# Two-sided softmax attention: log-sums added to stored row tiles and transposed, in place of log-sums spread over the partitions

## The chip, the cores and the metric

One core of a Trainium2 chip runs the kernel. The metric is the device time of one launch in microseconds. Engines: TensorE (PE; PEld is its weight load), VectorE (DVE), ScalarE (ACT), GpSimd (POOL) and SyncE (SP), which only issues DMAs. Engines run their own programs in order and meet at semaphores.

## What is computed

Two images of 128 channels and 32 x 32 = 1024 tokens go through an attention block whose weights are normalised over rows and then over columns, and then through a mixture of 8 experts, 2 of them for each token:

```python
negC = jnp.einsum('bnd,bmd->bnm', q, k)
logm = jnp.log(1.0 / N + 1e-08).astype(x.dtype)
u = logm - jax.nn.logsumexp(negC, axis=-1)
vpot = logm - jax.nn.logsumexp(negC + u[..., None], axis=-2)
pi = jnp.exp(negC + u[..., None] + vpot[:, None, :])
out = jnp.einsum('bnm,bmd->bnd', pi, v)
...
x = x + _L0_conv_ref(_ln_c(x), L0_conv_W, L0_conv_b)
t = _to_tokens(x)
t = t + _L0_ffn_ref(_ln_t(t), L0_ffn_Wg, ...)
```

The kernel keeps the negated logits (k carries the sign), so that a minimum stands where a softmax has its maximum, and the exponential is taken with scale -1 and the minimum as bias.

## The kernel before

For each of the two batches there is a **row stage** and then a **column stage**, each of NT = 8 tiles of 128 x 1024 logits.

Row stage, tile i: TensorE computes the logits of 128 rows (`row_logits`, with the helper `logits`: three products of split q and k, for two halves of 512, line L501) into one of three buffers of two PSUM banks (`row_buf`: two halves of `ps_s`, and `ps_o`). VectorE takes the minimum of each row (`row_guard`, L926). ScalarE takes the exponential and its row sum (`row_exps`, L744), which frees the buffer. After tiles 0 to 5, and again after 6 and 7, ScalarE takes the logarithm of the sums (`row_log`, L754) and VectorE subtracts the minimum (`row_logsumexp`, L933). That gives the row log-sums as columns, one number per partition.

The column stage needs them along the free axis. So TensorE spreads them over all partitions with 8 products with the identity (`spread_lse`, L532), and ScalarE copies the result to SBUF (`copy_lse` into `lse_bc`, L761).

Column stage, tile i: TensorE computes the same logits again, transposed (`col_logits`), into a half of `ps_s`. VectorE adds `lse_bc`, writes the sum to `negz` in SBUF and takes its minimum, in one instruction (`col_logit`, L942). ScalarE takes the exponential and its sum (`col_exps`, L767). VectorE scales a tile of v with the reciprocal (`scale_v`, L949 and L953), and TensorE adds the tile's product to the output in `ps_o` (`plan_v`, L543, four products of 512). In TensorE's program `col_logits` of tile i + 2 stands before `plan_v` of tile i.

The column stage of batch 0 also holds the work that prepares batch 1: mean, centring, variance, three steps of a normalisation on VectorE (`norm`, L888 to L896), the products for q, k and v (L483, L490), their copies on ScalarE (`qk_copy`), and `qk_low` (L272) and `add_v_bias` (L902) on VectorE.

The routing of batch 0 lies in the row stage of batch 1: TensorE transposes x to tokens (`route_tokens`, L559); VectorE takes moments, then, after the row tiles 4, 5 and 6, picks the two experts of each token in 14 short steps (`route_pick`, L967; in numbers 4, 5 and 5) and, after the last row tile, copies counts and finds tile numbers (`route_rank`, L1045 and L967). GpSimd takes a reciprocal root in 13 small steps (`route_rstd`, L372 to L380) and, when the counts are there, works out a slot for each token (`route_slots`, L389 to L402) and issues 16 indirect DMAs that scatter the tokens to DRAM (L429). SyncE then loads the expert tiles back (L304), TensorE transposes the first two (`tokens`, L585) and the 46 expert tiles begin (`hidden`, L662; `outputs`, L671). In TensorE's program `tokens(0)` and `tokens(1)` stand in the last column stage before `plan_v` of its last tile. The routing of batch 1 goes the same way under the first experts. `lse_bc` and `negz` serve again later for results that are gathered, and at the start as zero padding.

Of the kernel before, what the change touches and what calls it, by code (L numbers as in the profile page):

```python
# [12 lines left out]
P = 128  # L13
# [4 lines left out]
def metaformer_block(  # L18
# [35 lines left out]
    with ExitStack() as ctx:  # L54
# [6 lines left out]
        def sem(name):  # L61
# [35 lines left out]
        row_ln = sb("row_ln", [P, B * NT])  # L97
        row_lse = sb("row_lse", [P, B * NT])
        col_min = sb("col_min", [P, B * NT])
        col_sum = sb("col_sum", [P, B * NT])  # L100
        col_inv = sb("col_inv", [P, B * NT])
        lse_bc = sb("lse_bc", [P, B, N])
        negz = sb("negz", [P, 2, N])
        plan = sb("plan", [P, 2, N])

# [32 lines left out]

        y1_quarters = lse_bc[:, :, :].rearrange("p b n -> p (b n)").rearrange("p (q r c) -> p q r c", q=QUARTERS, c=C)
        y1_tok = y1_quarters.rearrange("p q (k t) c -> p k q t c", k=TOP)  # L140
# [3 lines left out]
        pads = [a[:, :, :].rearrange("p h n -> p (h n)")[:, 0:(to - at) * (C + 1)].rearrange("p (g c) -> p g c", c=C + 1)  # L144
                for a, (at, to) in zip((negz, lse_bc), PADS)]

# [18 lines left out]
        row_mm, row_min_done, row_exp, col_mm = sem("row_mm"), sem("row_min_done"), sem("row_exp"), sem("col_mm")  # L165
        row_ln_done, row_lse_done, lse_mm, lse_bc_done = (
            sem("row_ln_done"), sem("row_lse_done"), sem("lse_mm"), sem("lse_bc_done"))
        negz_done, col_exp, col_inv_done, vs_done, pv_mm, t_done = (
            sem("negz_done"), sem("col_exp"), sem("col_inv_done"), sem("vs_done"), sem("pv_mm"), sem("t_done"))
        t_tr, route_step, xf_done, gate_mean_mm, gate_centred, gate_mm, gate_copied = (  # L170
# [32 lines left out]

        LSE_PARTS = [range(0, NT - 2), range(NT - 2, NT)]

# [61 lines left out]
        def qk_low(engine, u, w):  # L267

            engine.wait_ge(qk_hi_done, 2 * u + w + 1)
            engine.wait_ge(qk_full, 2 * u + w + 1)  # L270
            lo, hi = (a[:, u // 2, w, cols(u % 2)] for a in (qk_lo, qk_hi))
            engine.tensor_tensor(lo, qk[:, w, :], hi.bitcast(F32), ALU.subtract).then_inc((q_split, k_split)[w], 1)  # L272

        block = ctx.enter_context(nc.Block())
# [45 lines left out]
        def _(pool):  # L320
# [61 lines left out]
            def route_slots(b):  # L382
# [19 lines left out]
                pool.tensor_copy(slot_of[:, b, :, :], slot_f[:, :, :]).then_inc(slots_done, 1)  # L402

            route_rstd(0)


# [54 lines left out]
        def _(pe):  # L461
# [43 lines left out]
            def row_logits(b, i):  # L505
                if i == 0:
                    pe.wait_ge(q_split, 2 * (b + 1))
                    pe.wait_ge(k_split, 2 * (b + 1))
                if b >= 1 and i < 2:
                    pe.wait_ge(negz_done, b * NT + i - 1)  # L510
                if i == 2:

                    pe.wait_ge((gate_centred, gate_copied)[b], 1)
                if i >= ROW_BUFS:
                    pe.wait_ge(row_exp, b * NT + i - ROW_BUFS + 1)
                logits(row_buf(i), 0, 1, b, i).then_inc(row_mm, 1)

            def col_logits(b, i):
                if i < 2:

                    pe.wait_ge(row_exp, b * NT + max(k for k in range(NT) if k % ROW_BUFS == i) + 1)
                else:
                    pe.wait_ge(negz_done, b * NT + i - 1)
                logits(ps_s[:, i % 2], 1, 0, b, i).then_inc(col_mm, 1)

            def spread_lse(b, part):
                if b == 0:
                    pe.wait_ge(consts_set, N_CONSTS)
                pe.wait_ge(row_lse_done, 2 * b + part + 1)
                for i in LSE_PARTS[part]:  # L530
                    j = b * NT + i
                    mm = pe.matmul(ps_o[:, i // (NT // 2), tile(i % (NT // 2))],  # L532
                                   row_lse[:, j:j + 1].to_broadcast([P, P]), ident[:, :], start=True, stop=True)
                mm.then_inc(lse_mm, 1)

            def plan_v(b, i):
                j = b * NT + i
                pe.wait_ge(col_exp, j + 1)
                pe.wait_ge(vs_done, j + 1)
                if i == 0:  # L540
                    pe.wait_ge(lse_bc_done, 2 * (b + 1))
                for h in range(BANKS):
                    mm = pe.matmul(ps_o[:, h, :], vs_sb[:, j % 2, :], plan[:, j % 2, cols(h)],  # L543
                                   start=(i == 0), stop=(i == NT - 1))
                mm.then_inc(pv_mm, 1)
# [33 lines left out]
            def tokens(g):  # L579
                pe.wait_ge(xs_in[g % ROWS], g // ROWS * 16 + 16)  # L580
                if g < 2:
                    pe.wait_ge(negz_done, B * NT - 1)
                else:
                    pe.wait_ge(xt_done, g)
# [18 lines left out]
            for b in range(B):  # L603
# [5 lines left out]
                if b >= 1:  # L609
                    route_rank(b - 1)  # L610
                    pe.wait_ge(row_exp, b * NT + NT - 2)
                    keep_warm(4)
                if b + 1 < B:
                    norm_mean(2 * b + 2)
                for part in range(2):
                    spread_lse(b, part)
                for i in range(2):
# [85 lines left out]
        def _(act):  # L703
# [35 lines left out]
            def row_exps(j):  # L739
                act.wait_ge(row_min_done, j + 1)  # L740
                if j % NT >= 2:
                    act.wait_ge(row_exp, j - 1)

                act.activation(plan[:, j % 2, :], row_buf(j % NT).rearrange("p h n -> p (h n)"), ACT.Exp,  # L744
                               bias=row_min[:, j:j + 1], scale=-1.0, accum_out=row_sum[:, j:j + 1])\
                    .then_inc(row_exp, 1)

            def lse_rows(b, part):
                return slice(b * NT + LSE_PARTS[part].start, b * NT + LSE_PARTS[part].stop)

            def row_log(b, part):
                r = lse_rows(b, part)
                act.wait_ge(row_exp, r.stop)
                act.activation(row_ln[:, r], row_sum[:, r], ACT.Ln).then_inc(row_ln_done, 1)  # L754

            def copy_lse(b, h):

                act.wait_ge(lse_mm, 2 * b + h + 1)
                if b == 0:
                    act.wait_ge(zero_filled, 16 * 3)  # L760
                act.activation(lse_bc[:, b, cols(h)], ps_o[:, h, :], ACT.Copy).then_inc(lse_bc_done, 1)  # L761

            def col_exps(j):
                act.wait_ge(negz_done, j + 1)
                if j >= 2:
                    act.wait_ge(pv_mm, j - 1)
                act.activation(plan[:, j % 2, :], negz[:, j % 2, :], ACT.Exp, bias=col_min[:, j:j + 1], scale=-1.0,  # L767
                               accum_out=col_sum[:, j:j + 1]).then_inc(col_exp, 1)

# [24 lines left out]
            for b in range(B):  # L794
                for i in range(NT):
                    row_exps(b * NT + i)
                    if b >= 1 and i == 4:
                        for k in range(NT // 2, NT):
                            route_norm(b - 1, k)
                    if i == NT - 2:  # L800
                        row_log(b, 0)
                row_log(b, 1)
                for h in range(2):
                    copy_lse(b, h)
                if b + 1 < B:
# [71 lines left out]
        def _(dve):  # L877
# [45 lines left out]
            def row_guard(j):  # L923

                dve.wait_ge(row_mm, j + 1)
                dve.tensor_reduce(row_min[:, j:j + 1], row_buf(j % NT).rearrange("p h n -> p (h n)"), AX.X, ALU.min)\  # L926
                    .then_inc(row_min_done, 1)

            def row_logsumexp(b, part):

                r = slice(b * NT + LSE_PARTS[part].start, b * NT + LSE_PARTS[part].stop)
                dve.wait_ge(row_ln_done, 2 * b + part + 1)
                dve.tensor_tensor(row_lse[:, r], row_ln[:, r], row_min[:, r], ALU.subtract).then_inc(row_lse_done, 1)  # L933

            def col_logit(j):
                dve.wait_ge(col_mm, j + 1)
                dve.wait_ge(lse_bc_done, 2 * (j // NT + 1))
                if j == 0:
                    dve.wait_ge(zero_filled, 16 * 3)
                if j >= 2:  # L940
                    dve.wait_ge(col_exp, j - 1)
                dve.tensor_tensor_reduce(out=negz[:, j % 2, :], in0=ps_s[:, j % 2].rearrange("p h n -> p (h n)"),  # L942
                                         in1=lse_bc[:, j // NT, :], scale=1.0, scalar=BIG, op0=ALU.add, op1=ALU.min,
                                         accum_out=col_min[:, j:j + 1]).then_inc(negz_done, 1)

# [142 lines left out]
            for b in range(B):  # L1088
                for i in range(NT):
                    row_guard(b * NT + i)  # L1090
                    if b >= 1:
# [6 lines left out]
                        if i in PICK_TILES:  # L1098
                            at = PICK_TILES.index(i)
                            for n in range(at * PICKS // len(PICK_TILES), (at + 1) * PICKS // len(PICK_TILES)):  # L1100
                                route_pick(b - 1, n)
                row_logsumexp(b, 0)
                if b >= 1:
                    for part in range(4):
                        route_rank(b - 1, part)
                row_logsumexp(b, 1)
                if b + 1 < B:
                    centre(2 * b + 2)
                for i in range(NT):
                    col_logit(b * NT + i)  # L1110
                    if b + 1 < B and i == 1:
# [147 lines left out]
```

## Time and profile before

| | us |
|---|---|
| median of 3 runs | 239.9 |
| lowest and highest run | 237.66 and 239.9 |
| the profiled execution, its own time | 236.02 |
| its span in the trace | 234.1 |

Busy shares of the span: TensorE 88%, its weight loads 70%, ScalarE 58%, VectorE 52%, GpSimd 38%. The chain of work that ended last is TensorE for 44% of the span, GpSimd 20%, DMA 12%, issue 11%, VectorE 8%. The granted clock of TensorE is 0.964 of full speed on average.

How to read it: times in the rows are microseconds from the span's start, and a mean duration in ns where a row says so. The chain is followed back from the last instruction, at each step to what released it. A busy share is a mean over stages that are limited by different engines, so each stage is read by itself.

### The profile page before, as it was taken

Reading aid. Unit: us, or ns where it says so; the run is one execution under the profiler, and the core shown is the slowest. Engines: PE = TensorE matmul, PEld = TensorE weight load, DVE = VectorE, ACT = ScalarE, POOL = GpSimd, SP = SyncE. Lnnn points to the kernel's source line nnn. Section 1 sums busy time; section 2 is a strip of 40 time slices with the busy share of each in tenths; the row PEclk is TensorE's granted clock in tenths of the full one; section 3 lists DMA queues with packets and bytes.
Section 4 is the critical chain, followed back from the end, with each engine's and each line's share of the span. In section 5 each row is a group of like instructions: output and inputs, shape, how many; then the busy total and the mean of one; then the engine's idle time right before and its main releaser. Section 6 shows DMA issues by size and latency. Waiting matters only on the chain.

```text
span 234.1 us, 4341 instructions
## 1 busy us (share of the span) xinstructions
PE 207.0 (88%) x1244; PEld 163.6 (70%) x1244; DVE 121.6 (52%) x331; ACT 136.5 (58%) x371; POOL 89.8 (38%) x192
## 2 busy tenths in 40 slices
PE   3897999999999959999879999999499889999523
PEld 0375767556658749555459999999499779999301
DVE  0276884587649893856437684333133233332535
ACT  2366686685462684644634796666266565666732
POOL 8100000000000406777403237777007777777640
PEclk9999999999999997999999999999999999999855
DMA  4999980000000000111140222323311232331184
GB/s 125 351 205 194 358 322 2 1 1 0 0 0 3 0 0 3 34 56 46 54 114 20 77 59 79 117 87 94 96 50 43 84 94 80 93 80 59 46 249 155
DMA packets 25702, 20.65 MB, mean 88 GB/s; under 512 B 4064, under 2 KB 21728, under 8 KB 25680
## 3 DMA queue, kind: packets, MB, share of 16 engines
q1 hardware_dynamic: 19520, 14.13, 22.5%
q0 software_dynamic: 2272, 4.67, 6.3%
q10 hardware_dynamic: 3888, 1.58, 2.4%
q8 instruction: 11, 0.18, 0.4%
q14 instruction: 11, 0.09, 0.1%
HBM read 11.18 MB, written 9.20 MB: 87 GB/s over the span
## 4 chain that ended last, share of the span: by engine, by line
PE 44%; POOL 20%; DMA 12%; issue 11%; DVE 8%; ACT 2%; SPq 1%; ACTq 0%; DVEq 0%; POOLq 0%
POOL xs_scratch L429 13%; PE ps_s L501 10%; PE ps_s L671 7%; PE ps_s L662 7%; PE ps_o L543 7%; DMA xs_sb<-xs_scratch 3%; POOL ys_scratch L437 3%; DVE row_min L926 3%; PE ps_a L471 2%; DMA conv_wt_sb<-conv_wt 2%; DMA lse_bc<-ys_scratch 2%; DMA xs_scratch<-seeds,slot_of 2%; DMA ys_scratch<-xn,xs_sb 2%; PE ps_o L501 2%; PE ps_a L483 1%
## 5 line engine op out<-in xcount | busy, mean ns | idle before, releaser
L833 ACT ACTIVATE plan<-ps_s,w_now 128x128 f32<-128x128 f32 x184 | 52.7, 370 | 32.8 <-PE ps_s L662 32.8
L671 PE MATMUL ps_s<-w_sb,plan 128*128 x368 | 49.3, 277 | 0.4 <-ACT plan L833 0.4
L662 PE MATMUL ps_s<-xt_sb,w_now 128*128 128x128 f32 x368 | 48.9, 276 | 0.0
L671 PEld LDWEIGHTS ps_s<-w_sb,plan 128*128 128x128 f32 x368 | 44.7, 192 | 1.0 <-issue 0.6
L662 PEld LDWEIGHTS ps_s<-xt_sb,w_now 128*128 128x128 f32 x368 | 44.8, 192 | 0.5 <-issue 0.5
L1157 DVE TENSOR_TENSOR xn<-ps_s,b_sb 128x128 f32<-128x128 f32 x46 | 13.4, 292 | 57.6 <-PE ps_s L671 55.2
L429 POOL DMA_INDIRECT xs_scratch<-seeds,slot_of x32 | 31.4, 980 | 10.3 <-issue 9.1
L372 POOL TENSOR_TENSOR rsq<-rsq 128x8 f32<-128x8 f32 x6 | 1.2, 208 | 81.6 <-DVE rsq L995 81.3
L543 PE MATMUL ps_o<-plan,vs_sb 128*128 128x512 f32 x64 | 30.3, 595 | 0.5 <-issue 0.2
L942 DVE CUSTOM_DVE_ANT_0 negz<-ps_s,lse_bc 128x1024 f32<-128x1024 f32 x16 | 19.6, 1223 | 14.4 <-PE ps_s L501 14.1
L767 ACT ACTIVATE plan<-negz,col_min 128x1024 f32<-128x1024 f32 x16 | 18.4, 1147 | 12.9 <-PE ps_o L543 9.4
L437 POOL DMA_INDIRECT ys_scratch<-xn,xs_sb x23 | 22.3, 970 | 7.6 <-issue 5.7
L501 PE MATMUL ps_s<-qk_hi 128*128 128x512 f32 x56 | 22.3, 480 | 1.4 <-DVE qk_lo L272 1.4
L442 POOL DMA_INDIRECT negz<-ys_scratch,slot_of x16 | 15.6, 973 | 16.3 <-DMA ys_scratch<-xn 11.8
L744 ACT ACTIVATE plan<-ps_s,row_min 128x1024 f32<-128x1024 f32 x12 | 13.4, 1116 | 13.9 <-DVE row_min L926 13.8
L1085 DVE COPY w_now<-w_sb 128x516 f32 x46 | 20.1, 439 | 0.8 <-issue 0.8
L543 PEld LDWEIGHTS ps_o<-plan,vs_sb 128*128 128x128 f32 x64 | 11.7, 189 | 11.0 <-issue 9.6
L501 PE MATMUL ps_s<-qk_lo,qk_hi 128*128 128x512 f32 x56 | 17.5, 394 | 0.0
L501 PE MATMUL ps_s<-qk_hi,qk_lo 128*128 128x512 f32 x56 | 17.4, 391 | 0.0
L585 PE MATMUL ps_o<-ident,xs_sb 128*128 128x128 f32 x44 | 12.2, 278 | 5.3 <-DMA xs_sb<-xs_scratch 5.3
L501 PEld LDWEIGHTS ps_s<-qk_hi 128*128 128x128 f32 x56 | 9.7, 189 | 8.6 <-issue 6.6
L926 DVE TENSOR_REDUCE row_min<-ps_s 128x1 f32<-128x1024 f32 x12 | 14.7, 1223 | 2.0 <-PE ps_s L501 1.6
(150 smaller groups left out, 266.3 us busy)
## 6 DMA issues: line engine op xcount, KB each, us to landing
w_sb<-w SPq DMA_DIRECT2D x2, 2048.0 KB, 16.2
xs_sb<-xs_scratch SPq DMA_DIRECT2D x23, 64.5 KB, 1.9
xs_scratch<-zeros SPq DMA_DIRECT2D x1, 1472.0 KB, 9.7
xs_sb<-xs_scratch SPq DMA_DIRECT2D x23, 64.0 KB, 1.9
ys_scratch<-xn ACTq DMA_DIRECT2D x23, 64.0 KB
x_sb<-x SPq DMA_DIRECT2D x4, 256.0 KB, 5.2
lse_bc<-ys_scratch SPq DMA_DIRECT2D x4, 256.0 KB, 3.8
xs_scratch<-negz SPq DMA_DIRECT2D x1, 774.0 KB, 14.1
```

The source lines that it names most:

```text
L429: pool.indirect_dma_start(to, bass.IndirectOffsetOnAxis(slot_of[:, b, k, i:i + 1], 0), row, None)\
L437: pool.indirect_dma_start(ys1_dram, bass.IndirectOffsetOnAxis(xs_sb[:, g % ROWS, C:C + 1].bitcast(I32), 0), ys1_sb[:, g % RING, :], None). ...
L442: pool.indirect_dma_start(y0_tok[:, k, i, :], None, ys0_dram, bass.IndirectOffsetOnAxis(slot_of[:, 0, k, i:i + 1], 0)).then_inc(y0_in[i], 16)
L501: mm = pe.matmul(out[:, h, :], a[:, b, stat, tile(i)], c[:, b, mov, cols(h)], start=(part == 0), stop=(part == 2))
L543: mm = pe.matmul(ps_o[:, h, :], vs_sb[:, j % 2, :], plan[:, j % 2, cols(h)], start=(i == 0), stop=(i == NT - 1))
L662: mm = pe.matmul(ps_h[:, g % 2, tile(k)], w1_now[:, g % RING, tile(k)], xt_sb[:, g % 2, :], start=True, stop=True)
L671: mm = pe.matmul(ps_y[:, g % 2, :], act_g[:, g % 4, tile(k)], w2_sb[:, bass.ds(expert[g], 1), k, :].rearrange("p o c -> p (o c)"), start=( ...
L767: act.activation(plan[:, j % 2, :], negz[:, j % 2, :], ACT.Exp, bias=col_min[:, j:j + 1], scale=-1.0, accum_out=col_sum[:, j:j + 1]).then_ ...
L833: ins = act.activation(act_g[:, g % 4, tile(k)], ps_h[:, g % 2, tile(k)], ACT.Gelu, bias=w1_now[:, g % RING, H + k:H + k + 1])
L926: dve.tensor_reduce(row_min[:, j:j + 1], row_buf(j % NT).rearrange("p h n -> p (h n)"), AX.X, ALU.min)\
L942: dve.tensor_tensor_reduce(out=negz[:, j % 2, :], in0=ps_s[:, j % 2].rearrange("p h n -> p (h n)"), in1=lse_bc[:, j // NT, :], scale=1.0, ...
L1085: dve.tensor_copy(w1_now[:, g % RING, :], w1_sb[:, bass.ds(expert[g], 1), :].rearrange("p o h -> p (o h)"))\
```

## The change

The column logits are not computed again. VectorE's `row_guard` now copies each row tile to `s_rows` in SBUF (8 tiles) while it takes the minimum, and the row exponential reads `s_rows`; the PSUM buffer is free after the guard. Logarithms are taken in five parts (tiles 0-1, 2-3, 4-5, 6, 7). Then `shift_row` adds the logarithm and subtracts the minimum, in place, over the tile of 128 x 1024: tiles 0 to 5 of each batch on GpSimd, 6 and 7 on VectorE. TensorE transposes blocks of 128 x 128 of the eight shifted tiles into a column tile in `ps_s` (8 transposes for each). VectorE only takes the minimum (`col_guard`), and the exponential reads `ps_s`, so that its buffer is freed by the exponential. `row_logsumexp`, `spread_lse`, `copy_lse` and the four filling products after the routing's rank (`keep_warm(4)`, with a wait) go out.

```diff
-        LSE_PARTS = [range(0, NT - 2), range(NT - 2, NT)]
+        LSE_PARTS = [range(0, 2), range(2, 4), range(4, 6), range(6, 7), range(7, 8)]
+        POOL_TILES = 6
...
+        def shift_row(engine, j, done):
+
+            part = next(n for n, tiles in enumerate(LSE_PARTS) if j % NT in tiles)
+            engine.wait_ge(row_ln_done, len(LSE_PARTS) * (j // NT) + part + 1)
+            engine.tensor_scalar(s_rows[:, j % NT, :], s_rows[:, j % NT, :], row_ln[:, j:j + 1], row_min[:, j:j + 1],
+                                 ALU.add, ALU.subtract).then_inc(done, 1)
...
+            for j in range(POOL_TILES):
+                shift_row(pool, j, shift_early)
             route_rstd(0)
-
+            for j in range(NT, NT + POOL_TILES):
+                shift_row(pool, j, shift_early)
...
                 if i >= ROW_BUFS:
-                    pe.wait_ge(row_exp, b * NT + i - ROW_BUFS + 1)
+                    pe.wait_ge(row_min_done, b * NT + i - ROW_BUFS + 1)
                 logits(row_buf(i), 0, 1, b, i).then_inc(row_mm, 1)
...
+                if i >= 2:
+                    pe.wait_ge(col_exp, b * NT + i - 1)
                 else:
-                    pe.wait_ge(negz_done, b * NT + i - 1)
-                logits(ps_s[:, i % 2], 1, 0, b, i).then_inc(col_mm, 1)
...
+                    pe.wait_ge(row_min_done, b * NT + NT - 1 + i)
+                for k in range(NT):
+                    if i == 0 and k < POOL_TILES:
+                        pe.wait_ge(shift_early, b * POOL_TILES + k + 1)
+                    elif i == 0:
+                        pe.wait_ge(shift_late, b * (NT - POOL_TILES) + k - POOL_TILES + 1)
+                    mm = pe.transpose(ps_s[:, i % 2, k // (NT // 2), tile(k % (NT // 2))], s_rows[:, k, tile(i)], ident[:, :])
+                mm.then_inc(col_mm, 1)
...
                     route_rank(b - 1)
-                    pe.wait_ge(row_exp, b * NT + NT - 2)
-                    keep_warm(4)
                 if b + 1 < B:
                     norm_mean(2 * b + 2)
-                for part in range(2):
-                    spread_lse(b, part)
...
-                act.activation(plan[:, j % 2, :], row_buf(j % NT).rearrange("p h n -> p (h n)"), ACT.Exp,
+                act.activation(plan[:, j % 2, :], s_rows[:, j % NT, :], ACT.Exp,
                                bias=row_min[:, j:j + 1], scale=-1.0, accum_out=row_sum[:, j:j + 1])\
                     .then_inc(row_exp, 1)
...
-                act.activation(plan[:, j % 2, :], negz[:, j % 2, :], ACT.Exp, bias=col_min[:, j:j + 1], scale=-1.0,
-                               accum_out=col_sum[:, j:j + 1]).then_inc(col_exp, 1)
+                act.activation(plan[:, j % 2, :], ps_s[:, j % 2].rearrange("p h n -> p (h n)"), ACT.Exp,
+                               bias=col_min[:, j:j + 1], scale=-1.0, accum_out=col_sum[:, j:j + 1]).then_inc(col_exp, 1)
...
-                    if i == NT - 2:
-                        row_log(b, 0)
-                row_log(b, 1)
-                for h in range(2):
-                    copy_lse(b, h)
+                    if any(i + 1 == tiles.stop for tiles in LSE_PARTS):
+                        row_log(b, next(n for n, tiles in enumerate(LSE_PARTS) if i + 1 == tiles.stop))
...
                 dve.wait_ge(row_mm, j + 1)
-                dve.tensor_reduce(row_min[:, j:j + 1], row_buf(j % NT).rearrange("p h n -> p (h n)"), AX.X, ALU.min)\
-                    .then_inc(row_min_done, 1)
...
+                if j >= NT:
+                    dve.wait_ge(col_mm, j // NT * NT)
+                    dve.wait_ge(row_exp, j - NT + 1)
+                dve.tensor_scalar(s_rows[:, j % NT, :], row_buf(j % NT).rearrange("p h n -> p (h n)"), 0.0, BIG,
+                                  ALU.add, ALU.min, accum_out=row_min[:, j:j + 1]).then_inc(row_min_done, 1)
+
+            def col_guard(j):
                 dve.wait_ge(col_mm, j + 1)
...
+                dve.tensor_reduce(col_min[:, j:j + 1], ps_s[:, j % 2].rearrange("p h n -> p (h n)"), AX.X, ALU.min)\
+                    .then_inc(col_min_done, 1)
...
-                row_logsumexp(b, 0)
+                shift_row(dve, b * NT + NT - 2, shift_late)
                 if b >= 1:
                     for part in range(4):
                         route_rank(b - 1, part)
-                row_logsumexp(b, 1)
+                shift_row(dve, b * NT + NT - 1, shift_late)
                 if b + 1 < B:
                     centre(2 * b + 2)
                 for i in range(NT):
-                    col_logit(b * NT + i)
+                    col_guard(b * NT + i)
```

`lse_bc` stays under the name `y1_rows` for its later use.

## Rows read from the trace of the kernel before

**Rows 1.** The profile's chain that ended last, shares of the span by line.
```profile
POOL xs_scratch L429 13%; PE ps_s L501 10%; PE ps_s L671 7%; PE ps_s L662 7%; PE ps_o L543 7%; DMA xs_sb<-xs_scratch 3%; POOL ys_scratch L437 3%; DVE row_min L926 3%; PE ps_a L471 2%; DMA conv_wt_sb<-conv_wt 2%; DMA lse_bc<-ys_scratch 2%; DMA xs_scratch<-seeds,slot_of 2%; DMA ys_scratch<-xn,xs_sb 2%; PE ps_o L501 2%; PE ps_a L483 1%
```

**Rows 2.** The chain in order of time: start, duration, engine, tile, line.
```profile
57.91 1.72 PE ps_o L543 x4
...
60.48 0.89 PE ps_a L490 x8
...
70.53 1.41 PE ps_s L501 x6
...
81.79 0.23 DVE gl L967
...
87.44 1.13 DVE row_min L926
88.65 0.21 DVE cen L1045
...
94.27 1.20 POOL xs_scratch L429
...
118.30 0.33 PE ps_s L585
118.63 1.74 PE ps_o L543 x4
```

**Rows 3.** Stretch: length, busy PE PEld DVE ACT POOL, granted clock, DMA.
```profile
42.00:70.00 28.00, 27.87 (x93) 15.80 (x91) 18.26 (x41) 17.62 (x29) 0.00 (x0) 1.00 0.00 1
...
84.00:86.00 2.00, 0.89 (x4) 0.38 (x2) 1.86 (x6) 1.61 (x4) 0.00 (x0) 1.00 0.00 0
...
88.00:90.00 2.00, 2.00 (x11) 2.00 (x11) 1.86 (x8) 1.36 (x3) 0.83 (x3) 0.50 0.03 8
...
164.00:166.00 2.00, 0.11 (x1) 0.00 (x0) 0.07 (x1) 1.14 (x4) 0.20 (x1) 1.00 0.10 33
```

**Rows 4.** Timeline, first handover: start, duration, engine, line, operation, shapes.
```profile
33.82 1.23 DVE L926 TENSOR_REDUCE row_min<-ps_s 128x1 f32<-128x1024 f32 x1 [0.16 <-PE ps_s L501]
...
36.32 0.20 ACT L754 ACTIVATE row_ln<-row_sum 128x2 f32<-128x2 f32 x1
...
38.97 1.22 DVE L942 CUSTOM_DVE_ANT_0 negz<-ps_s,lse_bc 128x1024 f32<-128x1024 f32 x1 [1.65 <-PE ps_s L501]
...
40.24 1.15 ACT L767 ACTIVATE plan<-negz,col_min 128x1024 f32<-128x1024 f32 x1 [1.54 <-DVE col_min L942]
```

**Rows 5.** Timeline, the first of three like passes of a norm on VectorE.
```profile
49.09 0.68 DVE L888 SCALAR_TENSOR_TENSOR newt<-ps_a,seeds 128x512 f32<-128x512 f32 x1
```

**Rows 6.** Timeline, eight transposes of x.
```profile
71.91 1.09 PE L559 MATMUL ps_a<-ident,x_sb 128*128 128x128 f32 x8
```

**Rows 7.** Timeline, GpSimd's elementwise instructions of several sizes.
```profile
1.68 1.39 POOL L330 MEMSET negz<- 128x1548 f32 x1
...
79.83 0.24 POOL L380 TENSOR_SCALAR rsq<-rsq 128x8 f32<-128x8 f32 x1
89.01 0.23 POOL L389 COPY rank<-cen 128x64 f32<-128x64 f32 x1 [8.93 <-DVE cen L1045]
...
91.52 0.32 POOL L398 TENSOR_TENSOR gl<-gl,tiles_e 128x64 f32<-128x64 f32 x1
91.92 0.45 POOL L400 TENSOR_TENSOR gl<-gl 128x128 f32<-128x128 f32 x1
```

**Rows 8.** Timeline, GpSimd and VectorE at the same time, and GpSimd alone.
```profile
90.81 0.23 POOL L396 TENSOR_SCALAR tiles_e<-tiles_e 128x8 f32<-128x8 f32 x1
...
138.11 1.11 POOL L391 TENSOR_TENSOR rank<-rank 128x64 f32<-128x64 f32 x3
...
138.41 0.22 DVE L967 TENSOR_TENSOR cmp<-e_upto,tiles_e 128x64 f32<-128x64 f32 x1
...
139.59 0.62 POOL L396 TENSOR_SCALAR tiles_e<-tiles_e 128x8 f32<-128x8 f32 x1
139.74 0.42 DVE L1085 COPY w_now<-w_sb 128x516 f32 x1
```

## What the change does to the time: a prediction

> **What bounds the kernel now.** I read the chain of waits first, by line and then in order of time. By line its largest piece is L429, the 16 scatters that GpSimd issues for the first batch and the 16 for the second [rows 1]. In order of time the reader is to see how one stage hands over to the next [rows 2]. TensorE carries the chain to 70.53, the start of the second batch's row stage. From there VectorE does: row minima, the moments and the picks of the routing, up to the copy of the counts at 88.65. Then GpSimd works out slots and starts its first scatter at 94.27, and the first expert tiles reach TensorE only at 118.30. In TensorE's program these two tiles stand before the last `plan_v`, so that product runs at 118.63, however early the column stage is done. Everything later hangs on this point. So a microsecond counts if it moves 70.53, or if it lies on the way of VectorE and GpSimd from there to 94.27. What the second batch's column stage gains is only slack.
>
> Then I read busy time by stretch [rows 3]: from 42 to 70 TensorE is busy for 27.87 of 28 us, so the first batch's column stage looks like TensorE's. Last I read the timeline around the first change from rows to columns [rows 4] and around the routing.
>
> **The column stage of the first batch.** A tile of logits costs three pairs of products, 1.41 us [rows 2]. Eight transposes cost less. The same call on x takes 1.09 us for eight with its tail [rows 6], and eight 128-column products in a stream take 0.89 [rows 2]. I take 0.89, so TensorE saves 0.5 us a tile, 4.0 in eight. That is the upper bound; the lower one is nothing, because a buffer of ps_s is now freed by the exponential (`col_exp`) and not by VectorE's add (`negz_done`). `plan_v` of the tile before is queued behind that wait. In program order the saving is eaten as follows. An exponential with its accumulator read is about 1.35 us (1.15 and a read of about 0.2) [rows 4]. The first one would end at 41.35, so tile 2's transposes run 41.4 to 42.3, and `plan_v` 0 (1.72) after `scale_v`, 42.6 to 44.3. In steps 3 and 4 VectorE has guard 1.23, scaling about 0.6 and three norm passes of 0.69 [rows 4, 5], 3.9 us, against TensorE's 0.89, 1.72 and a product of half of that, 3.5. In steps 5 to 7 ScalarE's two copies of q and k stand before the next exponential. Carried through, the stage ends at 69.6 where it was 70.5: 0.9 us gained with the handover below. TensorE's surplus becomes waiting.
>
> **The handover of the first batch.** Out go `row_logsumexp`, 16 spreading products, two copies. In come three more Ln of 0.20, which push the last one from 36.32 to about 37.0 [rows 4]; then `shift_row` of tile 7 on VectorE, the centring of x (0.69, hidden in a wait before), and the first guard. A shift from SBUF to SBUF is bounded by the 128x516 copy, 0.42 [rows 8], and a whole pass of 1024 from PSUM, 1.23 [rows 4]; twice the copy is 0.84 with its start counted twice, so I take 0.7. The first column guard then starts at 38.7 (38.97), a gain of 0.25, inside the 0.9.
>
> **The row stage of the second batch.** It starts 0.9 earlier. The guard now writes the tile too. The column pass of before does just that, with an accumulator, in 1.22, like the plain minimum's 1.23 [rows 4]: 0.1 for eight. Behind the last guard (87.44) VectorE now has the shift of tile 14, 0.7, ahead of `route_rank`'s copy of the counts [rows 2]; its own wait, for the Ln of tile 14, is over by about 87. So 88.65 becomes 88.55: gain and new work cancel. The removed `keep_warm` and its wait lie behind `route_rank` on TensorE, off this way.
>
> **GpSimd's six tiles.** They stand ahead of `route_slots`, and so of all scatters. No such instruction is in the trace. One-input work: a memset of 1548 takes 1.39, 0.9 ns an element, a copy of 64 takes 0.23. Two-input work: 0.32 at 64 and 0.45 at 128, 2.0 ns an element [rows 7]. So a tile costs 1.0 to 2.2 us; I take 1.1, as it has one tensor input. After `route_rstd`, which ends at 80.07 [rows 7], so 79.2 now, four tiles run to 83.6. The last two wait for the Ln of tile 13, about 85.2, and end at 87.4, hidden under the guards that last to 88.55. That cover is gone above 1.6 us a tile.
>
> **Who waits for whom in SBUF.** This is the term that decides. GpSimd's scalar operation takes 0.23 at 90.81 and 0.62 at 139.59, where a VectorE copy runs 139.74 to 140.16; it ends just after the copy [rows 8]. So the two engines can exclude each other for a whole instruction. For VectorE's two-input operations the trace decides little: one at 138.41 keeps its 0.22 inside three of GpSimd's [rows 8], but those are short. Lower bound: no wait. Upper bound: each two-input pick waits for the shift that is running. I take the wait, since the only rows with long instructions show it. The picks begin at 81.79, now 80.9, inside the four shifts (79.2 to 83.6). Three of the first four have two inputs. The first waits 0.5 for the end of tile 9's shift; tile 10's follows it, and the second pick waits 1.1; tile 11's follows that, and the fourth waits 0.8. The guard of tile 13 comes 2.4 late. The last two shifts move with it, to about 87.2 to 89.4, and meet the picks of tile 14 (four of five with two inputs): 0.4 and 1.1. Together 3.9 us; the counts are copied at 92.4. GpSimd's shifts are done by then, and every scatter starts 3.9 later. The Trainium skill, SBUF — State Buffer, "Who interferes with whom", says that a VectorE instruction with two SBUF inputs and a GpSimd instruction that reads SBUF shut each other out, not only VectorE's fast copies; rows 8 agree for the copy and do not show it for the adds. By that rule the sum is the one below, without it about 236.
>
> **TensorE's clock.** With the column stage early and the tokens late, TensorE would stand idle some 3 to 5 us before 118. It did little in 84 to 86, and the granted clock was 0.50 (the 1.2 GHz level) in 88 to 90; it did as little in 164 to 166, at 1.00 [rows 3]. So between nothing and `plan_v` at half speed, 1.7 us more. I take nothing in the sum and keep 1.7 for the range.
>
> **Sum.** 236.0 (the profiled execution) - 0.9 + 0.8 (tile 14's shift and the guards) + 3.9 = 239.8. The median of the runs shown, 239.9, is 3.9 above that execution; so the prediction is 243.7.
>
> **Rivals.**
> A, forecast: picks wait for the shifts; 239.8, with the clock 241.5.
> B, not slower: no such wait. For it: 138.41. Then 236.0 - 0.9 + 0.8 = 235.9, with the clock 237.6, a median of 239.8 to 241.5. It decides below some 2 us of waiting. In it the change takes away a stage's work and the end does not move, as the scatters start where they did.
> C, GpSimd at 2.2 us a tile. For it: the two-input rows; against it: copy and memset. The first six tiles, from about 28.3 (two exponentials and their Ln), end at 42 where 38.0 was needed: 4 us; the second six, from 83 to 97, hold the slots back 8.5 us in all: 244.6, a median of 248.5.
> D, faster: the column stage gives nearly all of TensorE's 4.2 us (the 27.87 of 28 speak for it, VectorE's steps 3 and 4 against it) and no pick waits: 3.3 below B, 232.6, a median of 236.5.
>
> **How the numbers follow.** A 0.46, B 0.32, C 0.07, D 0.15. A measurement of this kernel can tell about 1% from no change, 2.4 us. A and C are slower, 0.53; B is the same, 0.32; D is faster, 0.15. A's own range is 241.5 to 246 (2 to 4 us of waiting, and the clock). The whole reaches down into D and up to C's edge: 235.5 to 247.5.
>
> **What would show it.** Right: two-input picks (L967) of 0.5 to 1.3 us instead of 0.22 while GpSimd shifts, the counts' copy near 92, the first scatter near 98; shifts of 1.1 us; VectorE's shift near 0.7; TensorE idle in the first column stage, which ends about 0.9 earlier. Wrong: picks at 0.22 and a scatter at 94 (B); shifts of 2 us and route_slots behind them (C); the second row stage starting before 68 (D). It would also be wrong if a guard that writes its tile cost much over 1.23, as 16 of them lie on VectorE's way.

## The result, and the profile after

The changed kernel takes 267.71 us (median of 4 runs, 266.3 to 267.93) where the kernel before took 238.78 (4 runs on the same chip): the ratio is 1.1298, with a 95% interval of 1.1242 to 1.1354. It is slower, as forecast, but by 29 us and not by 4. Medians, here and below, count every run of a kernel, while ratios leave out the runs that took over 1.5% longer than its fastest. The profiled execution has a span of 266.0 us against 234.1.

First the page of the kernel after: the chain by line, and the groups of what the change added (busy us, mean ns of one | idle before, releaser).

```profile
POOL s_rows L278 17%; POOL xs_scratch L439 11%; PE ps_s L664 7%; PE ps_s L673 7%; PE ps_o L547 6%; POOL ys_scratch L447 3%; DMA xs_sb<-xs_scratch 3%; PE ps_s L539 2%; DMA xs_scratch<-seeds,slot_of 2%; DMA conv_wt_sb<-conv_wt 2%; DMA y_rows<-ys_scratch 2%; DMA ys_scratch<-xn,xs_sb 2%; PE ps_s L511 2%; PE ps_a L481 1%; POOL negz L452 1%
...
L278 POOL TENSOR_SCALAR s_rows<-s_rows,row_ln,row_min 128x1024 f32<-128x1024 f32 x12 | 46.0, 3840 | 21.0 <-ACT row_ln L753 21.0
...
L923 DVE TENSOR_REDUCE col_min<-ps_s 128x1 f32<-128x1024 f32 x16 | 19.6, 1222 | 33.0 <-PE ps_s L539 32.8
...
L918 DVE TENSOR_SCALAR_CACHE_REDUCE s_rows<-ps_s 128x1024 f32<-128x1024 f32 x12 | 14.7, 1223 | 1.6 <-PE ps_s L511 0.6
```

GpSimd's shift was not on the chain's list at all in [rows 1], as it did not exist; now it leads with 17%, and one tile takes 3.84 us. The guard that writes its tile takes 1.22, as the plain minimum did. Next the chain in order of time (start, duration, what), to be read against [rows 2].

```profile
27.69 23.07 POOL s_rows L278 x6
50.80 2.61 PE ps_s L539 x11
...
82.83 1.40 PE ps_s L511 x6
...
92.39 10.94 POOL s_rows L278 x3
103.33 0.62 issue
103.96 11.34 POOL s_rows L278 x3
...
144.72 0.48 PE ps_s L589
145.20 3.42 PE ps_o L547 x4
...
198.58 1.71 PE ps_s L664 x8
200.50 1.54 PE ps_s L673 x8
```

So the time can be booked. Six shifts in a row end at 50.80, and only then does the first column stage begin; the second row stage starts at 82.83 and not at 70.53, 12.3 later. There the second six shifts run from 92.39 to 115.30, although VectorE copied the counts at 103.00; `route_slots` stands behind them, the first scatter starts at 120.58 (94.27 before) and the tokens reach TensorE at 144.72 (118.30): 26.4 later. The last 5.5 us of the 31.9 of span come behind the two waits for tokens, most of them where TensorE works slowly: the product that took 1.74 at 118.63 takes 3.42 at 145.20, and eight products of the expert loop take 1.71 instead of 0.89. The busy time by stretch shows why (columns as in [rows 3]):

```profile
38.00:51.00 13.00, 1.62 (x4) 0.75 (x5) 0.02 (x1) 0.63 (x1) 12.75 (x4) 0.50 0.00 0
51.00:55.00 4.00, 4.00 (x14) 2.81 (x14) 2.45 (x2) 1.20 (x2) 0.00 (x0) 0.50 0.00 0
...
110.00:116.00 6.00, 1.13 (x4) 0.84 (x5) 0.00 (x0) 0.00 (x0) 5.84 (x5) 0.50 0.00 0
...
139.00:144.00 5.00, 0.01 (x1) 0.02 (x1) 0.83 (x2) 0.34 (x1) 1.56 (x2) 0.97 0.17 51
144.00:146.00 2.00, 1.74 (x4) 0.93 (x5) 0.00 (x0) 0.55 (x2) 0.00 (x0) 0.50 0.50 134
```

In the first and third of these rows GpSimd's shifts are nearly all the work. TensorE, nearly idle there and again from 139 to 144, was granted half its clock (0.50, the 1.2 GHz level) when work came.

Last, VectorE's timeline of the kernel after, around the picks (line L947, and L1019 for the last; L278 is VectorE's own shift). GpSimd's shifts start at 92.38, about 96.2 and about 100.0.

```profile
96.44 0.22 DVE L947 TENSOR_REDUCE gs<-gl 128x8 f32<-128x64 f32 x1
96.70 0.77 DVE L947 TENSOR_TENSOR gl<-gl,gs 128x64 f32<-128x64 f32 x1
97.50 0.23 DVE L947 SCALAR_TENSOR_TENSOR gl<-gl 128x64 f32<-128x64 f32 x1
...
99.29 0.23 DVE L947 TENSOR_TENSOR gl<-gl,e_rank 128x64 f32<-128x64 f32 x1
...
100.22 0.99 DVE L1019 TENSOR_TENSOR gs<-gs 128x8 f32<-128x8 f32 x1
...
102.27 0.81 DVE L278 TENSOR_SCALAR s_rows<-s_rows,row_ln,row_min 128x1024 f32<-128x1024 f32 x1
...
104.37 1.35 DVE L278 TENSOR_SCALAR s_rows<-s_rows,row_ln,row_min 128x1024 f32<-128x1024 f32 x1
```

Two picks wait, 0.55 and 0.83 us longer than 0.22 and 0.16. Both waits end some 1.3 us after the start of a shift. The two-input pick at 99.29, in the midst of a shift, does not wait.

### The profile page after: what moved, and what is told of

Same layout as the page of the kernel before. It is cut to its first block, busy times and chain, and to the rows that moved or that the text cites. A ratio compares the mean times of both kernels' runs of the same rounds, so it can differ in the third digit from the quotient of the medians.

```text
span 266.0 us, 4329 instructions
## 1 busy us (share of the span) xinstructions
PE 205.7 (77%) x1236; PEld 162.0 (61%) x1236; DVE 127.0 (48%) x331; ACT 134.9 (51%) x373; POOL 135.5 (51%) x204
## 4 chain that ended last, share of the span: by engine, by line
POOL 37%; PE 31%; DMA 11%; issue 10%; DVE 6%; ACT 4%; SPq 1%; DVEq 0%; POOLq 0%; ACTq 0%
POOL s_rows L278 17%; POOL xs_scratch L439 11%; PE ps_s L664 7%; PE ps_s L673 7%; PE ps_o L547 6%; POOL ys_scratch L447 3%; DMA xs_sb<-xs_scratch 3%; PE ps_s L539 2%; DMA xs_scratch<-seeds,slot_of 2%; DMA conv_wt_sb<-conv_wt 2%; DMA y_rows<-ys_scratch 2%; DMA ys_scratch<-xn,xs_sb 2%; PE ps_s L511 2%; PE ps_a L481 1%; POOL negz L452 1%
## 5 line engine op out<-in xcount | busy, mean ns | idle before, releaser
L278 POOL TENSOR_SCALAR s_rows<-s_rows,row_ln,row_min 128x1024 f32<-128x1024 f32 x12 | 46.0, 3840 | 21.0 <-ACT row_ln L753 21.0
L664 PEld LDWEIGHTS ps_s<-xt_sb,w_now 128*128 128x128 f32 x368 | 46.6, 198 | 1.0 <-issue 1.0
L539 PE MATMUL ps_s<-ident,s_rows 128*128 128x128 f32 x128 | 22.8, 322 | 28.6 <-POOL s_rows L278 27.1
L539 PEld LDWEIGHTS ps_s<-ident,s_rows 128*128 128x128 f32 x128 | 18.1, 166 | 38.7 <-POOL s_rows L278 30.0
L759 ACT ACTIVATE plan<-ps_s,col_min 128x1024 f32<-128x1024 f32 x16 | 17.8, 1111 | 37.7 <-DVE col_min L923 28.4
L923 DVE TENSOR_REDUCE col_min<-ps_s 128x1 f32<-128x1024 f32 x16 | 19.6, 1222 | 33.0 <-PE ps_s L539 32.8
L547 PE MATMUL ps_o<-plan,vs_sb 128*128 128x512 f32 x64 | 33.4, 648 | 0.6 <-DVE vs_sb L933 0.5
L746 ACT ACTIVATE plan<-s_rows,row_min 128x1024 f32<-128x1024 f32 x16 | 18.4, 1147 | 14.3 <-DVE s_rows L918 13.8
L918 DVE TENSOR_SCALAR_CACHE_REDUCE s_rows<-ps_s 128x1024 f32<-128x1024 f32 x12 | 14.7, 1223 | 1.6 <-PE ps_s L511 0.6
L815 ACT ACTIVATE xt_sb<-ps_o 128x128 f32<-128x128 f32 x44 | 12.9, 294 | 3.0 <-PE ps_o L589 2.9
```

Source lines behind the costliest of these rows:

```text
L278: engine.tensor_scalar(s_rows[:, j % NT, :], s_rows[:, j % NT, :], row_ln[:, j:j + 1], row_min[:, j:j + 1], ALU.add, ALU.subtract).then_in ...
L539: mm = pe.transpose(ps_s[:, i % 2, k // (NT // 2), tile(k % (NT // 2))], s_rows[:, k, tile(i)], ident[:, :])
L664: mm = pe.matmul(ps_h[:, g % 2, tile(k)], w1_now[:, g % RING, tile(k)], xt_sb[:, g % 2, :], start=True, stop=True)
L746: act.activation(plan[:, j % 2, :], s_rows[:, j % NT, :], ACT.Exp, bias=row_min[:, j:j + 1], scale=-1.0, accum_out=row_sum[:, j:j + 1])\
L923: dve.tensor_reduce(col_min[:, j:j + 1], ps_s[:, j % 2].rearrange("p h n -> p (h n)"), AX.X, ALU.min)\
```

## The experiments

Two theories stood against each other at first. S: the loss is the length of GpSimd's pass. R: the engines hold each other up, so that VectorE's picks and guards are late whatever a shift costs. Later the question was where the gain of the transposes goes (K: TensorE's clock; N: somewhere else).

**What sets the price of a shift.** In the place of the twelve shifts stand other operations on the same tiles:

```diff
-                shift_row(pool, j, shift_early)
+                if n == 0:
+                    ins = pool.tensor_scalar(t, t, ln, None, ALU.add)
+                elif n == 1:
+                    ins = pool.tensor_scalar(t, t, 1.0, 2.0, ALU.add, ALU.subtract)
...
+                elif n == 10:
+                    ins = pool.tensor_scalar(t, t, ln, mn, ALU.mult, ALU.add)
```

> The changed kernel with GpSimd's twelve shifts replaced by twelve forms on the same tiles (left out: the shift itself, so only durations are read). Batch 0: add of one pointer; add and subtract of two constants; add of one constant; two-input add of a broadcast column; copy; add and subtract of two pointers. Batch 1: the same two pointers on 512 columns; multiply and add of constants; multiply by a constant; two-input add of the tile to itself; multiply and add of two pointers; multiply by one pointer. Theory P (the pointer operands cost): constants take 1.1 us, one pointer about 2.4, two 3.8. Theory O (each arithmetic step is a pass of its own): one step about 1.9 and two steps 3.8, constants or pointers. Theory W (waiting for VectorE's port): all forms alike near 3.8, shorter when VectorE is idle. Half a tile 1.9 by P and O.

GpSimd's timeline of this kernel (start, duration, line, operation; names behind the first one are per-row operands):

```profile
28.23 2.86 POOL L416 TENSOR_SCALAR s_rows<-s_rows,row_ln 128x1024 f32<-128x1024 f32 x1 [21.52 <-ACT row_ln L783]
31.07 3.63 POOL L418 TENSOR_SCALAR s_rows<-s_rows 128x1024 f32<-128x1024 f32 x1
34.68 2.76 POOL L420 TENSOR_SCALAR s_rows<-s_rows 128x1024 f32<-128x1024 f32 x1
37.42 2.32 POOL L422 TENSOR_TENSOR s_rows<-s_rows,row_ln 128x1024 f32<-128x1024 f32 x1
39.69 1.03 POOL L424 COPY s_rows<-s_rows 128x1024 f32<-128x1024 f32 x1
40.73 3.77 POOL L426 TENSOR_SCALAR s_rows<-s_rows,row_ln,row_min 128x1024 f32<-128x1024 f32 x1
...
86.12 2.09 POOL L428 TENSOR_SCALAR s_rows<-s_rows,row_ln,row_min 128x512 f32<-128x512 f32 x1
88.18 1.08 POOL L430 TENSOR_SCALAR s_rows<-s_rows 128x1024 f32<-128x1024 f32 x1
89.23 2.79 POOL L432 TENSOR_SCALAR s_rows<-s_rows 128x1024 f32<-128x1024 f32 x1
91.98 1.89 POOL L434 TENSOR_TENSOR s_rows<-s_rows 128x1024 f32<-128x1024 f32 x1
93.86 1.20 POOL L436 TENSOR_SCALAR s_rows<-s_rows,row_ln,row_min 128x1024 f32<-128x1024 f32 x1
95.05 2.85 POOL L438 TENSOR_SCALAR s_rows<-s_rows,row_ln 128x1024 f32<-128x1024 f32 x1
```

Constants instead of per-row operands change little (3.63 against 3.77), so theory P fails. The shift takes 3.77 while VectorE is idle (L426), and 3.77 to 4.20 in the changed kernel, so W fails too. And two steps of arithmetic can be short, against O. What matters is which operations stand in one instruction: add and subtract 3.77 (L426), multiply and add 1.20 (L436) with the same two operands, 1.08 with constants (L430). One addition alone takes 2.76 to 2.86 and one multiplication alone 2.79 to 2.85 (L432, L438), so it is not the multiplication that is cheap but the pair. Why, these runs do not show. A copy takes 1.03, and a two-input addition (1.89, and 2.32 with a repeated column) is cheaper than adding one number a row. The Trainium skill, GPSIMD Engine Reference, section 4.1 "Engine selection", gives elementwise work to VectorE and puts GpSimd at roughly line rate for one input and at half for two. Here the measurement differs: VectorE takes 0.81 for the same tile where GpSimd shifts nothing (the median of its sixteen shifts in the kernel that follows); multiply and add on GpSimd stays within 1.5 times that, while add and subtract, with one input as well, is 4.7 times it.

**GpSimd's share of the tiles.** All sixteen shifts on VectorE, those of the first batch between its guards; and then tiles 0 and 1 of each batch back on GpSimd:

```diff
-        POOL_TILES = 6
+        POOL_TILES = 0
...
+                    if b == 0 and i >= 3:
+                        shift_row(dve, b * NT + i - 3, shift_late)
...
-                shift_row(dve, b * NT + NT - 1, shift_late)
+                for k in range(NT - 3 if b == 0 else 0, NT):
+                    shift_row(dve, b * NT + k, shift_late)
```

> The changed kernel with all shifts on VectorE: in the first batch between the row guards, in the second behind route_rank. Theory S (GpSimd's pass of 3.84 us a tile, six in a row, is the whole loss): the time falls from 267 to about 240 (VectorE's passes of 0.7 make the first handover some 2 us later than with a fast shift, those of the second batch are hidden before the tokens), first scatter near 96. Rival R (the new structure itself costs: PSUM freed by the exponential, guards that write the tile, no filling products): it stays above 250 although GpSimd shifts nothing.

> As e1, but tiles 0 and 1 of each batch are shifted by GpSimd and six by VectorE. Theory S with 3.8 us a tile: both tiles are done at about 35 in the first batch and 87 in the second, ahead of what needs them, so the time is within 1% of e1, near 239. Rival R: above 250 as e1.

Measured: 242.99 us, 1.0252 (1.0123 to 1.0381) of the kernel before, and 241.8, 1.0204 (1.0105 to 1.0303). With no shift on GpSimd a loss of 13.0% shrinks to 2.5%, as S says, and two tiles on GpSimd in VectorE's shadow cost nothing more. What is left stands on VectorE and behind it: in the chain of the first of the two, eight shifts run in a row before the second column stage's first minimum. The later scatters then wait for ScalarE's `seeds`, which stand behind exponentials of that late stage, and the product behind the wait for tokens takes 2.57 and not 1.74.

```profile
90.59 5.94 DVE s_rows L278 x8
...
107.67 0.36 ACT seeds L769
108.29 0.95 POOL xs_scratch L439
...
122.15 2.57 PE ps_o L547 x4
```

**The transposes alone.** Rows are stored and transposed, but log-sums are spread and added by VectorE as before:

```diff
-                logits(ps_s[:, i % 2], 1, 0, b, i).then_inc(col_mm, 1)
+                for k in range(NT):
+                    mm = pe.transpose(ps_s[:, i % 2, k // (NT // 2), tile(k % (NT // 2))], s_rows[:, k, tile(i)], ident[:, :])
+                mm.then_inc(col_mm, 1)
```

> The kernel before with one part of the change alone: guards store the tile, transposes of the unshifted tiles take the place of the second logits, and the log-sums are spread and added by VectorE as before. If the transposes are worth what the prediction's walk says, the first batch's column stage ends some 1 to 2 us earlier and the total is 235 to 238 beside 238.8; if the full 0.5 us a tile came through it would be 4 us faster; if storing the tile or the transposes cost, over 240.

Measured: 238.79 us, ratio 1.0034 (0.9972 to 1.0097), the same. Yet in its trace the second row stage starts 45.80 us after the first (20.93 to 66.73), where it was 48.17 before (22.36 to 70.53): 2.4 us are gained and then lost. The busy time by stretch around the two waits for tokens:

```profile
111.00:114.00 3.00, 0.13 (x2) 0.13 (x1) 0.77 (x2) 0.59 (x1) 0.00 (x0) 0.95 0.22 65
114.00:116.00 2.00, 1.67 (x4) 0.86 (x5) 0.00 (x0) 0.55 (x2) 0.00 (x0) 0.50 0.50 135
...
164.00:166.00 2.00, 0.00 (x0) 0.00 (x0) 0.00 (x0) 0.00 (x0) 0.00 (x0) 0.73 0.26 57
166.00:168.00 2.00, 1.99 (x9) 1.98 (x10) 0.00 (x0) 0.28 (x1) 0.00 (x0) 0.50 0.72 170
```

TensorE is done earlier, waits longer at the first wait, and works at 0.50 behind both. That made K. The execution traced here took 239.44 us (the ten reach from 235.35 to 239.59) and, counted from the first row stage's start, ends 4.8 us later than the trace of before, so it shows more loss than the ratio. For the five executions behind the ratio there is only the mean granted clock, 0.943 to 0.955, against 0.951 to 0.966 for the kernel before on the same chip.

**The fast form, and the clock.** The changed kernel with a small subtraction that makes the log-sum ready, and then multiply by 1 and add; and the same with 20 products of nobody's use ahead of each wait for tokens:

```diff
+                    step_done(pool.tensor_tensor(row_lse[:, r], row_ln[:, r], row_min[:, r], ALU.subtract))
+                pool.tensor_scalar(s_rows[:, j % NT, :], s_rows[:, j % NT, :], 1.0, row_lse[:, j:j + 1],
+                                   ALU.mult, ALU.add).then_inc(done, 1)
```

```diff
                     if b + 1 == B and i == NT - 2:
+                        fill(20, 1)
                         tokens(0)
...
+                if p + 2 == TB:
+                    fill(20, B)
```

> The changed kernel with GpSimd's twelve shifts written as multiply by 1 and add (log-sum minus minimum, made ready per part by a small GpSimd subtraction) instead of add and subtract. Theory S (the loss is the length of GpSimd's pass, 3.84 us a tile, and nothing else): a tile now takes 1.1 to 1.4 us as the multiply-and-add rows of the form run did, GpSimd is done with a batch's six about 0.3 to 1.5 us after the last row's logarithm, the second row stage starts at 69.5 to 71, the first scatter at 94 to 98, and the time is 236 to 241. Theory R (VectorE and GpSimd hold each other up, so that the picks wait whatever the length): the first batch is as before but the counts copy, at 88.65 before, stays beyond 95 and the time is 244 to 250.

> The same kernel as the multiply-and-add one, and TensorE multiplies 20 small products of nobody's use ahead of each of its two waits for tokens. Theory K (while TensorE waits for tokens with nothing to do its granted clock falls to half, and the work behind the wait is paid at half clock): the clock is 1.00 in the slices behind both waits, the last output products of the last column stage take 1.74 us and not 3.42, and the time is 2 to 4 us below that of the multiply-and-add kernel. Theory N (the clock's fall is hidden behind the token loop's own waits): within 0.7 us of it.

Measured: 243.03 without the products, but its four runs reach from 238.26 to 243.88, too far apart for a ratio; 238.85 with them, 1.0048 (0.9997 to 1.0099). Even the slowest of the four, with another pair of operations in the shift, is 23.8 us below the changed kernel, so S holds. That the products help here is likely and not shown by these two kernels alone. The group of the shifts on the page of the filled kernel:

```profile
L418 POOL TENSOR_SCALAR s_rows<-s_rows,row_lse 128x1024 f32<-128x1024 f32 x12 | 13.9, 1170 | 0.6
```

And its timeline, with GpSimd's shifts (two to a row) and the VectorE picks that are clearly longer than 0.22:

```profile
76.76 2.26 POOL L418 TENSOR_SCALAR s_rows<-s_rows,row_lse 128x1024 f32<-128x1024 f32 x2
...
78.25 0.83 DVE L967 TENSOR_TENSOR gl<-gl,rsq 128x64 f32<-128x64 f32 x1
...
79.28 2.23 POOL L418 TENSOR_SCALAR s_rows<-s_rows,row_lse 128x1024 f32<-128x1024 f32 x2
...
79.64 0.83 DVE L967 TENSOR_TENSOR gl<-gl,gs 128x64 f32<-128x64 f32 x1
...
83.50 2.22 POOL L418 TENSOR_SCALAR s_rows<-s_rows,row_lse 128x1024 f32<-128x1024 f32 x2
...
83.83 0.86 DVE L967 TENSOR_TENSOR gl<-gl,gs 128x64 f32<-128x64 f32 x1
...
84.73 1.06 DVE L967 TENSOR_TENSOR gl<-gl,e_rank 128x64 f32<-128x64 f32 x1
```

A shift takes 1.17 us, and four picks with two inputs wait until the running shift ends: the first from 78.25 to 79.08, where the pair begun at 76.76 ends at 79.02. Together they take 2.7 us over their 0.22 each. From the second row stage's start to the copy of the counts this kernel needs 21.5 us (66.93 to 88.42), the one with transposes alone 18.1 (66.73 to 84.85); the difference of 3.4 is these 2.7 and one shift of 0.72. So the column stage's gain, 2.9 us here (45.24 against 48.17, from the first row stage's start to the second's), is eaten by VectorE's waits and the shift, and the time stays the same.

**Where the transposes' gain goes.** Three kernels on the stored and transposed rows, and a control. One has its first two column tiles ahead of the spreading of the last two log-sums, and 20 products at each wait; the next has the order of before, with 14 and 12 products; the next has 5 more ahead of `route_rank`; and the control is the kernel before with 14 and 12.

```diff
-                for part in range(2):
-                    spread_lse(b, part)
+                spread_lse(b, 0)
                 for i in range(2):
                     col_logits(b, i)
+                spread_lse(b, 1)
```

> The kernel before with rows stored and transposed (log-sums still spread over partitions and added by VectorE), the first two transposes ahead of the spreading of the last two log-sums, and 20 small products ahead of each wait for tokens. Theory K (the gain of the transposes, 2.4 us at the second row stage, was given back by TensorE's clock in the two waits for tokens): the clock stays at 1.00 there, the last output products take 1.74 us, and the time is 2 to 4 us below the kernel before. Theory N: within 0.7 us of it.

> The kernel before with rows stored and transposed (log-sums still spread over partitions and added by VectorE, in the order of before), and small products on TensorE ahead of its two waits for tokens: 14 ahead of the first, 12 ahead of the second, as a product took 0.22 us (40 matmuls in 4.46 us) and the waits last about 3.4 us. Theory K (the transposes bring the second row stage 2.4 us forward, and TensorE's clock in the waits for tokens takes it back): the second row stage starts at 67 to 68.5, the tokens at 114.5 to 116, the last output products take 1.74 us, and the time is 2 to 3.5 us below the kernel before. Theory N (the gain is lost elsewhere than in the clock): within 1 us of it.

> The same with 5 more products in the second row stage, ahead of the ranking of the first batch's tokens, where the granted clock of the stored kernel was 0.50 from 84 to 87 and 0.53 from 87 to 90. Theory K: the clock stays at 1.00 there, the second column stage starts 0.5 to 1.5 us earlier and the time falls by as much again, as long as the first tokens do not wait for the scatters instead. Theory N2 (the scatters set the tokens, and the second column stage is not on the path): no difference between the two.

> The kernel before with the same small products ahead of TensorE's two waits for tokens (14 and 12) and nothing else. In the profile of before the granted clock behind both waits was 1.00 (115 to 120 and 165 to 170), so if theory K is right the products alone are worth nothing: within 0.8 us of the kernel before, and what the stored and filled kernel gained came from the transposes. If the products alone gave 2 us or more, the transposes would not be what gained.

| kernel | median, us | ratio to before, 95% interval |
|---|---|---|
| transposes alone | 238.79 | 1.0034, 0.9972 to 1.0097 |
| moved ahead, 20 and 20 | 239.05 | 1.0038, 0.9987 to 1.0089 |
| 14 and 12 | 235.26 | 0.986, 0.9797 to 0.9923 |
| 14 and 12, and 5 more | 235.35 | 0.9916, 0.9879 to 0.9954 |
| the kernel before, 14 and 12 | 238.32 | 0.9976, 0.9926 to 1.0026 |

The first was a miss of its own making. The second row stage starts 48.81 us after the first and not 45.80. Half of these 3.0 us is the spreading that was moved behind 16 transposes and came late; the other half is the first `plan_v`, which took 3.50 and not 1.96, as the granted clock was 0.50 from 43 to 46. And 40 matmuls of 4.46 us outlasted the wait for tokens. With fewer products and the old order the clock stays up, here the stretches behind the two waits:

```profile
116.00:118.00 2.00, 1.93 (x12) 1.29 (x11) 0.00 (x0) 0.56 (x2) 0.00 (x0) 1.00 0.51 138
...
168.00:170.00 2.00, 2.00 (x21) 2.00 (x20) 0.74 (x3) 1.31 (x5) 0.00 (x0) 1.00 0.65 152
```

and the kernel is 1.4% faster than before; its interval lies apart from that of the transposes alone. The control shows that the products by themselves give nothing that can be told from no change. So the idle products keep the clock up behind both waits and give back what the transposes had lost, as K says; this version beats both kernels, by little. The 5 further products keep the clock at 1.00 from 84 to 90 too (0.50 in 87 to 90 without them), and the time does not move by what the runs can tell. Between K and N2 this does not decide. Without the 5, the chain does pass through the second column stage: ScalarE's `seeds` at 102.38 release the scatter at 103.00. With them the scatters run from 90.35 without waiting for it, and the tokens reach TensorE 93.68 us after the first row stage's start and not 94.19.

## Why the prediction was wrong

The step that failed is the price in "a tile costs 1.0 to 2.2 us; I take 1.1, as it has one tensor input". It measured 3.84, outside both bounds. They came from a memset, a copy and small two-input operations [rows 7], and the only arithmetic on one input there has 8 columns (0.24 us). Over 1024 columns a single addition took 2.76 to 2.86, already above the upper bound, so that was not one. The prediction itself had said "that cover is gone above 1.6 us a tile", and that rival C at 2.2 would hold the first column stage and the slots back; C's mechanism happened at 3.84, with 12.3 and 14.0 us in place of 4 and 4.5. With multiply and add in place of add and subtract a tile took 1.17, and the second row stage and the first scatter were back at 66.93 and 94.68.

Point by point:

- VectorE's waits, called the term that decides: 3.9 us were forecast. In the changed kernel they were 1.4 on the picks and cost nothing, as GpSimd was later than VectorE anyway; so that the kernel came out slower, as forecast, was luck, as the loss came by another way. With the short form they were 2.7, on four picks, and the waiting went as described: each lasts until the running shift ends. The mechanism was right for the price that was assumed, its size was 1.2 too large. The Trainium skill, SBUF — State Buffer, section "Who interferes with whom", has a two-input VectorE instruction and a GpSimd instruction that reads SBUF exclude each other; the short shifts agree. The long ones agree only in their first 1.3 us or so, and the measurement decides: the picks at 97.50 and 99.29 ran at 0.23 inside them.
- The column stage and its handover, 0.9 together: mis-sized. With the short form, counted from the first row stage's start, the first column minimum starts 1.2 earlier (15.38 us after it and not 16.61, forecast 0.25), and the second row stage 2.9 earlier. Rival D's upper end of 4.2 was not reached.
- Guard 1.22, forecast 1.23: right. Eight transposes 0.87, forecast 0.89: right. VectorE's shift, forecast 0.7: right, as undisturbed it costs 0.72 on the chain (0.81 in the timeline, where neighbours overlap); beside GpSimd's it took up to 1.62.
- TensorE's clock, "nothing in the sum", 1.7 kept for the range: it should have been in. The 1.7 came at the first wait (3.42 for 1.74). Behind the second wait, which the prediction did not price, three groups of eight products took 5.0 us and not 2.8; the tokens there were 29.0 us late, the end of the span 31.9.
- With the short form and the clock kept up the kernel is at 1.0048, which is rival B's time and not A's: the gain, three times what was forecast, and the waits cancel.

## What to carry to other kernels

Price an instruction on GpSimd by its very operations: the same pass over 1024 columns costs from 1.0 to 3.8 us, and the rows of other operations did not bound it. When a stage is made faster ahead of a wait, look at what TensorE does in the longer wait: the work behind it may be paid at half clock, and a few idle products, no more than fit in the wait, keep the gain. Where VectorE works on the path, keep GpSimd's passes over SBUF tiles away from its two-input instructions.

## What was not expected of the hardware

On GpSimd multiply and add over 128x1024 takes 1.1 to 1.2 us, but one addition or one multiplication alone 2.8 to 2.9, and add and subtract 3.6 to 3.8 (2.09 for half the tile). A shift of 1.17 us blocks VectorE's two-input instructions to its end, one of 3.84 only in its first 1.3 us or so. And TensorE's granted clock behind a wait of some 3 us was 0.50 in some kernels and 1.00 in others: before, two stretches of 2 us with 0.11 and 0.67 us of work kept 1.00 ([rows 3] has the first); with transposes alone a wait of like length did not. What sets it was left open.
